# Attention and convolution in one block with shared buffers, and GpSimd's low pass without its wait for the next group's pairs

## The edit

Both blocks become one. The convolution's tiles and banks are allocated first, and attention's tiles are views of them and of the decoder's, so neither has to end before the other begins. The epilogue of batch 6 runs earlier, that of batch 7 is written out by tile. While it runs, VectorE, ScalarE and GpSimd make the pairs of groups 0 and 1 for the other seven batches; those of batch 7 follow alone, their low half on VectorE. The decoding of the first third is put among this work, that of the second into the convolution's groups 3 and 4. GpSimd's low pass of a group waits for its high half alone.

```diff
--- before.py
+++ after.py
@@ -80,10 +80,12 @@
             cT = sb("ctx_transposed", [P, KC, B, S], F32, mid)
-            attention(nc, X, vT, cT, tab, x, ctx_in, ctx_t, tables, wc, bc, wd, bd, wo, bo, skip, qk_rows, kpad, t_rows, s_rows)
             weights = Decoder(nc, mid, packed, scales)
             norm = Norm(nc, mid)
-            mixing(nc, X, vT, cT, tab, weights, norm, t_rows, s_rows)
+            with ExitStack() as early:
+                mix = Mixing(nc, early, vT, cT, weights, t_rows, s_rows)
+                attention_and_mixing(nc, X, vT, cT, tab, x, ctx_in, ctx_t, tables, wc, bc, wd, bd, wo, bo, skip, qk_rows, kpad,
+                                     t_rows, s_rows, weights, norm, mix)
...
-    FIRST, LAST = -31, HEADS + 20
+    FIRST, LAST = -31, HEADS + 3
...
-            for table in (self.PRO, self.EPI if b < B - 1 else self.EPI_END):
+            for table in (self.PRO, self.EPI if b < B - 2 else self.EPI_END if b < B - 1 else {}):
...
+        kv32, kv_hi, kv_lo, z, toe = mix.kv32, mix.kv_hi, mix.kv_lo, mix.z, mix.toe
+        s32 = weights.s32[:].rearrange("p c e o n -> p (c e o n)")
+        wqk_hi, wqk_lo = (kv_hi[:, 0, h * 2 * D:(h + 1) * 2 * D] for h in range(2))
+        wc_hi, wc_lo = (chunks_of(kv_lo[:, 0, h * D:(h + 1) * D]) for h in range(2))
+        wv_hi, wv_lo = (kv_lo[:, 0, (2 + h) * D:(3 + h) * D] for h in range(2))
+        wo_hi, wo_lo = (chunks_of(z[:, 1, h * 2 * D:(h + 1) * 2 * D].bitcast(F16)) for h in range(2))
...
+        xn = kv32[:, 0, 0:TT * D].rearrange("p (t d) -> p t d", t=TT)
+        xn2 = s32[:, 0:TT * D].rearrange("p (t d) -> p t d", t=TT)
+        xT_hi, xT_lo = (chunks_of(kv32[:, 0, (2 + h) * D:(3 + h) * D].bitcast(F16)) for h in range(2))
+        c32, csw = (toe[:, 0, h].bitcast(F32) for h in range(2))
+        c_hi, c_lo = (toe[:, 1, h].rearrange("p (r s) -> p r s", r=2) for h in range(2))
...
+        stack = [a.rearrange("p (a j s) -> p a j s", a=2, j=QUAD) for a in (kv_hi[:, 1], kv_hi[:, 2], kv_lo[:, 1], kv_lo[:, 2])]
...
+        p32 = kv32[:, 1].rearrange("p (r t s) -> p r t s", r=PR, t=TT)
+        p_hi, p_lo = (z[:, 0, h * 2 * D:(h + 1) * 2 * D].bitcast(F16).rearrange("p (r t s) -> p r t s", r=PR, t=TT) for h in range(2))
...
+        pS, pST = [mix.bank(0, 0), mix.bank(0, 1)], [mix.bank(0, 2), mix.bank(0, 3)]
+        pO, pU = [mix.bank(1, 0), mix.bank(1, 1)], [mix.bank(1, 2), mix.bank(1, 3)]
...
-                sp.wait_ge(s_cT, 16 * KC)
+                sp.wait_ge(s_rows, 16 * ROW_PARTS)
+                sp.wait_ge(s_c, B)
+                mix.load_toeplitz(sp, 0)
+                weights.load(sp, 0, 0)
+                product(sp, "qk", LAST_B, QPB - 1)
+                product(sp, "v", LAST_B, TT - 1)
+                mix.load_toeplitz(sp, 1)
+                sp.wait_ge(s_sk, LAST_B * TT)
+                weights.load(sp, 0, 1)
+                sp.wait_ge(s_end, E_WO1)
+                mix.load_toeplitz(sp, 2)
+                sp.wait_ge(s_sk, B * TT)
+                weights.load(sp, 0, 2)
+                mix.sync(sp)
...
+                product(pool, "c", LAST_B, 0)
+                product(pool, "v", LAST_B, TT - 1)
+                mix.low_of_others(pool, 0)
+                last_power(0)
+                pool.wait_ge(s_st, HEADS)
+                mix.low_of_others(pool, 1)
+                last_power(1)
+                add_skip(LAST_B, 0)
+                mix.low(pool, 2)
+                add_skip(LAST_B, 1)
+                for g in range(3, XG):
+                    mix.low(pool, g)
+                pool.wait_ge(s_end, E_SK1)
+                for c in range(FIRST_THIRDS):
+                    weights.sums(pool, 0, 0, c, True)
...
+                pe.wait_ge(s_on, QUADS)
+                last_oT(0).then_inc(s_end, 1)
+                last_oT(1).then_inc(s_end, 1)
+                last_wo(0).then_inc(s_end, 1)
+                last_wo(1).then_inc(s_end, 1)
+                pe.wait_ge(s_xn2, 1)
+                transposes(chunks_of(pU[0]), xn2[:, 0, :]).then_inc(s_end, 1)
+                pe.wait_ge(s_vn, LAST_B * TT + 1)
+                nc.tensor.matmul(pO[0], group, skp[:, 0, :], start=True, stop=True).then_inc(s_end, 1)
+                pe.wait_ge(s_mx, HEADS)
+                pe.wait_ge(s_nmc, QUADS)
+                pe.wait_ge(s_e, HEADS)
+                for c in range(KC):
+                    mix.convolve(pe, 0, c)
+                pe.wait_ge(s_xn2, 2)
+                transposes(chunks_of(pU[1]), xn2[:, 1, :]).then_inc(s_end, 1)
+                pe.wait_ge(s_vn, LAST_B * TT + 2)
+                pe.wait_ge(s_vT, LAST_B * TT + 1)
+                nc.tensor.matmul(pU[0], group, skp[:, 1, :], start=True, stop=True).then_inc(s_end, 1)
+                pe.wait_ge(s_sk, LAST_B * TT + 1)
+                mix.convolve(pe, 1, 0)
+                pe.wait_ge(s_x1, B * TT)
+                mix.convolve(pe, 1, 1)
+                pe.wait_ge(s_sk, B * TT)
+                mix.convolve(pe, 1, 2)
+                pe.wait_ge(s_vT, B * TT)
+                mix.convolve(pe, 1, 3)
+                for g in range(2, XG):
+                    for c in range(KC):
+                        mix.convolve(pe, g, c)
...
+                last_oT_high(0)
+                act.wait_ge(s_pv, HEADS)
+                last_oT_high(1)
+                product(act, "qk", LAST_B, QPB - 1)
+                mix.high_of_others(act, 0)
+                act.wait_ge(s_st, HEADS)
+                mix.high_of_others(act, 1)
+                last_vT_copy(0)
+                mix.high_of_last(act, 0)
+                mix.high_of_last(act, 1)
+                mix.high(act, 2)
+                last_vT_copy(1)
+                for g in range(3, XG):
+                    mix.high(act, g)
...
+                dve.wait_ge(s_cT, 16 * KC)
+                dve.wait_ge(s_vT, LAST_B * TT)
+                product(dve, "c", LAST_B, 0)
+                mix.pairs_of_others(0)
+                last_oT_low(0)
+                last_oT_low(1)
+                dve.wait_ge(s_pl, HEADS)
+                mix.pairs_of_others(1)
+                last_add(0)
+                written(attention_moments(LAST_B, 0))
+                last_variance(0)
+                product(dve, "qk", LAST_B, QPB - 1)
+                product(dve, "v", LAST_B, TT - 1)
+                written(weights.bits(dve, 0, 0))
+                last_norm(0)
+                last_add(1)
+                written(attention_moments(LAST_B, 1))
+                dve.wait_ge(s_vT, LAST_B * TT + 1)
+                mix.pairs_of_last(0)
+                mix.pairs_of_last(1)
+                mix.low_of_last(dve, 0)
+                mix.low_of_last(dve, 1)
+                last_variance(1)
+                last_skip_term(0)
+                mix.pairs(dve, 2)
+                last_norm(1)
+                written(weights.values())
+                weights.scaled(0, 0)
+                last_skip_term(1)
+                mix.weigh(dve, 0)
+                mix.pairs(dve, 3)
+                for g in range(1, XG):
+                    if g + 3 < XG:
+                        if g + 3 == XG // TT:
+                            dve.wait_ge(s_vT, B * TT)
+                        mix.pairs(dve, g + 3)
+                    if g == 3:
+                        written(weights.bits(dve, 0, 1))
+                    if g == 4:
+                        written(weights.values())
+                        weights.scaled(0, 1)
+                    mix.sums(dve, g - 1)
+                    mix.weigh(dve, g)
+                mix.sums(dve, XG - 1)
...
-                @block.gpsimd
-                def _(pool):
-                    for g in range(XG):
-                        pool.wait_ge(s_kvhi, g + 1)
-                        pool.wait_ge(s_kv, min(g + 2, XG))
-                        nc.gpsimd.tensor_tensor(kv_lo[:, g % KR], kv32[:, g % 2], kv_hi[:, g % KR],
-                                                ALU.subtract).then_inc(s_kvlo, 1)
...
-                    pairs(0)
-                    pairs(1)
-                    pairs(2)
-                    for g in range(XG - 1):
-                        if g + 3 < XG:
-                            pairs(g + 3)
-                        if g:
-                            sums(g - 1)
-                        weigh(g)
-                    sums(XG - 2)
-                    written = counted(dve, s_first, 0)
-                    for c in range(FIRST_THIRDS):
-                        written(weights.bits(dve, 0, c))
-                        written(weights.values())
-                        weights.scaled(0, c)
-                        if c == 0:
-                            weigh(XG - 1)
-                    sums(XG - 1)
...
+    def convolve(self, pe, g, c):
+        r = g % 2
+        if c == 0:
+            pe.wait_ge(self.s_toe[g % self.TR], 16 * (g // self.TR + 1))
+            if g < self.EARLY:
+                pe.wait_ge(self.s_mainlo, g + 1)
+            pe.wait_ge(self.s_kvlo, g + 1)
+        if g > 1:
```

(154 more changed lines are left out.)

220 lines of the change are left out of this document (87 added, 133 removed).

## The computation

```python
x = x + attn(layernorm(x), W_c, b_c, W_d, b_d, W_o, b_o)
x = x + mix(layernorm(x), k, bias, ctx, ctx, 8)
x = x + ffn(layernorm(x), gate, up, down)        # 4-bit codes with scales, MLP_DIM 4096

def mix(v, k, bias, x1, x2, num_heads):          # B, D, L = 8, 256, 512; H = 32 groups of 8 positions
    kv = vr[:, :, :, None, :] * x2r[:, :, None, :, :]
    y = irfft(rfft(kv, n=2 * L) * rfft(k, n=2 * L)[None, :, None, None, :], n=2 * L)[..., :L]
    y = y + kv * skip
    return einsum('bhijl,bhil->bhjl', y, x1r)
```

## Baseline

| what | value |
|---|---|
| time, median of 3 (lowest to highest) | 1585.8 us (1582.96 to 1587.35) |
| profiled execution | 1585.99 us, span 1584.2 us, mean granted clock 0.961 |
| busy over the span | PE 1435.8, DVE 1388.0, ACT 574.4, POOL 462.3 us |
| 300 to 340 us | PE 31.09, DVE 26.51, ACT 24.65, POOL 27.34 us busy |
| 340 to 367 us | PE 9.74, DVE 12.17, ACT 5.61, POOL 7.29 us busy, granted clock 0.72 |
| 367 to 470 us | PE 102.90, DVE 96.67, POOL 61.97 us busy, granted clock 0.97 |
| 470 to 584 us | PE 109.41, DVE 113.83, POOL 66.80 us busy, granted clock 1.00 |
| pairs_lo on POOL, 32 times | 4058/4080/4092 ns (min, median, max) |
| pairs on DVE, 32 times | 2280/2284/2293 ns |
| pairs_hi on ACT | 1.91 us |
| two thirds decoded on DVE at the end of the second block | 578.13 to 581.46 and 583.72 to 587.57 us |
| last sum of the convolution | 587.57 us, 2.28 us |
| first matmul of the feed-forward block | 590.97 us |

### Its profile

One profiled execution on the slowest core, in us unless ns is written; L12 is line 12 of the kernel. 1 busy time (PEld: TensorE's weight loads), 2 busy tenths in 40 slices (PEclk: granted clock), 3 DMA queues, 4 the chain that ended last, 5 costly groups with the idle time before them and its releaser, 6 DMA issues.

```text
span 1584.2 us, 27207 instructions
## 1 busy us (share of the span) xinstructions
PE 1435.8 (91%) x10976; PEld 980.1 (62%) x10976; DVE 1388.0 (88%) x2007; ACT 574.4 (36%) x910; POOL 462.3 (29%) x353
## 2 busy tenths in 40 slices
PE   4778878967999976789999999999999999999998
PEld 2545656633444435557777777777777777777775
DVE  5878989756999997779999999999999999999975
ACT  3756767732222215522322323222222232232221
POOL 3545656645666643401001001011110100100100
PEclk8889999988999988899999999999999999999999
DMA  7556743302111100001000000010010100000002
GB/s 257 151 167 177 210 125 103 96 13 80 40 42 40 40 25 16 27 14 41 28 27 28 27 28 28 28 31 24 29 39 22 33 28 28 27 28 28 1 1 107
DMA packets 69205, 90.40 MB, mean 57 GB/s; under 512 B 5684, under 2 KB 38964, under 8 KB 68568
## 3 DMA queue, kind: packets, MB, share of 16 engines
q1 hardware_dynamic: 61680, 69.77, 14.3%
q10 hardware_dynamic: 7400, 18.89, 4.4%
HBM read 61.31 MB, written 27.26 MB: 56 GB/s over the span
## 4 chain that ended last, share of the span: by engine, by line
PE 56%; DVE 4%; issue 1%; ACT 1%; POOL 0%; DVEq 0%; ACTq 0%; POOLq 0%
PE ff_p_down L1334 20%; PE ff_p_a L1327 10%; PE ff_p_b L1327 10%; PE ff_p_c L1327 10%; PE ff_p_xT L1327 5%; DVE residual L1589 1%; DVE ff_gate_up L1600 1%; DVE ctx_transposed L1596 1%; DVE residual L1573 0%; DVE ff_gate_up L1637 0%; DVE ff_w_lo L1244 0%; DVE ff_stats L922 0%; DVE ff_w_lo L1246 0%; DVE ctx_transposed L1642 0%; ACT ff_xn L972 0%
## 5 line engine op out<-in xcount | busy, mean ns | idle before, releaser
L1489 ACT ACTIVATE ff_gate_up<-ff_gate_up 128x512 f32<-128x512 f32 x128 | 80.7, 630 | 496.1 <-DVE ff_gate_up L1600 496.1
L886 POOL TENSOR_TENSOR weight_sums<-weights 128x256 f32<-128x256 f32 x32 | 29.4, 920 | 733.1 <-DVE weights L873 733.1
L1041 PE MATMUL p_conv<-pairs_hi,toeplitz_halves 128*128 128x512 f16 x640 | 194.8, 382 | 11.7 <-POOL pairs_lo L1060 11.4
L1334 PE MATMUL ff_p_down<-ff_down_hi,norm_t 128*128 128x512 f16 x512 | 195.6, 382 | 8.2 <-DVE ctx_transposed L1642 6.1
L1334 PE MATMUL ff_p_down<-ff_down_lo,norm_t 128*128 128x512 f16 x512 | 195.4, 382 | 0.0
L1334 PE MATMUL ff_p_down<-ff_down_hi,ctx_transposed 128*128 128x512 f16 x512 | 195.2, 381 | 0.0
L344 POOL TENSOR_TENSOR p_lo<-p,p_hi 128x512 f16<-128x512 f32 x128 | 152.9, 1198 | 127.9 <-ACT p_hi L583 127.7
L1589 DVE SCALAR_TENSOR_TENSOR residual<-ff_p_down,residual 128x512 f32<-128x512 f32 x256 | 163.4, 678 | 0.9 <-PE ff_p_down L1334 0.9
L1060 POOL TENSOR_TENSOR pairs_lo<-pairs,pairs_hi 128x2048 f16<-128x2048 f32 x32 | 130.5, 4080 | 82.2 <-DVE pairs L1072 82.2
L1327 PE MATMUL ff_p_b<-norm_t,ff_w_hi 128*128 128x256 f16 x528 | 143.9, 273 | 0.0
L1327 PE MATMUL ff_p_b<-ctx_transposed,ff_w_hi 128*128 128x256 f16 x528 | 143.9, 273 | 0.0
(11 more groups left out here) (201 smaller groups left out, 3643.3 us busy)
## 6 DMA issues: line engine op xcount, KB each, us to landing
qk_rows<-qk SPq DMA_DIRECT2D x96, 128.0 KB, 2.0
qk_stacked<-qk_rows SPq DMA_DIRECT2D x64, 192.0 KB, 2.9
codes<-packed SPq DMA_DIRECT2D x48, 256.0 KB
code_scales<-scales SPq DMA_DIRECT2D x48, 256.0 KB
toeplitz_rows<-norm_t ACTq DMA_DIRECT2D x16, 640.0 KB, 5.1
toeplitz_halves<-toeplitz_rows SPq DMA_DIRECT2D x32, 256.0 KB, 3.1
ctx_natural<-ctx_natural_in ACTq DMA_DIRECT2D x8, 512.0 KB, 3.9
ctx_transposed<-ctx_t ACTq DMA_DIRECT2D x4, 1024.0 KB, 7.2
```

Source lines behind the costliest of these rows:

```text
L886: pool_.tensor_tensor(s1, a21, a22, ALU.add).then_inc(self.s_s1, 1)
L1041: last = nc.tensor.matmul(pY[r][:, c * PAIRS:(c + 1) * PAIRS], toe[:, g % TR, half, cols], v_[:, g % KR, pairs_of], start=(n == 0), stop=( ...
L1334: last = nc.tensor.matmul(down_bank(g, tb, t)[:], h16(h_, tb, n)[:, t * P:(t + 1) * P], w_[:, r, n, :], start=(n == 0 and m == 0), stop=(n ...
L1489: nc.scalar.activation(cc[:, n, 0], cc[:, n, 0], ACT.Gelu_apprx_tanh, scale=GU_OUT).then_inc(s_gelu, 1)
```

## Forecast, written ahead of the run

The prediction took VectorE to set the convolution's pace, about 6.7 us a group. 20 us saved against 29 lost gave 9 us lost, taken as 6 because half speed might not hold throughout: 1592 us, range 1568 to 1603.

## Measured

Slower: a run takes 1.9% more time than it did.

| | median | lowest to highest | runs |
|---|---|---|---|
| before | 1584.38 us | 1581.59 to 1587.35 | 4 |
| after | 1612.99 us | 1607.28 to 1616.56 | 4 |

The change makes the kernel slower by 28.6 us: the ratio is 1.0192, with a 95% interval of 1.0149 to 1.0236. The profiled execution of the changed kernel took 1609.53 us, its span is 1607.7 us.

The account below looks back on a forecast made before the run.

Parts of the forecast that it names:

- That the low pass would fall on the pairs, and cost time: Convolution groups: low pass starts 2.0 us after the pairs end, next pairs at 4.4 us, 1.6 us of pass left.
- How the overlap costs: Convolution's pairs beside GpSimd's low pass: 1.05 us more of VectorE a group, 29 us (23 to 34) over 28 groups.
- half speed: Pairs beside a low pass: contention slows VectorE to half, as read from the skip product, 1.52 us against 0.75.
- What the merging saves: Boundary between attention and convolution, with the decoding: together 20 us saved, 16 to 24.
- an earlier first product: Start of the convolution: most pairs made beside the last batch's chain, first product at 350 instead of 367.1, 17 us earlier.
- the decoding: Moved out of attention's end: costs VectorE about the same elsewhere, less some 1.7 us that fits into idle time.
- the block boundary: Between attention and convolution: having one block instead of two saves a little, no separate figure given.
- The sum: Whole kernel: 20 us saved against 29 lost, net 9 us lost, taken as 6; slower had 0.48.
- The way to the other side: Convolution's pairs, with broadcast views as operands, hardly slowed by GpSimd; the 20 us stand alone: 1566 us; faster had 0.33.

Follow-up runs that it names:

- the two-block kernel: The kernel before with only GpSimd's wait for the next group's pairs taken away; 1621.62 us, ratio 1.0275 (1.0239 to 1.0311).

## Afterwards

### Why the kernel got slower by 28.6 us, and where the prediction went wrong

**The main cause.** Without the wait for the next group's pairs, GpSimd's low pass of a group starts as soon as the high half is there, and so it is still running when VectorE comes to the next pairs. A pairs instruction reads both operands from SBUF; while a low pass runs it does nothing, and then takes nearly its whole time: it ends 2.14 us after the low pass, 3.85 us after its start, instead of 2.28. VectorE has no slack in the convolution (busy 245.62 of the 246 us from 371 to 617), so a group takes 8.24 us instead of 6.65. With nothing but the wait put back in the changed kernel it took 1581.19 us, the same as the kernel before beside it (1579.59; ratio 1.0008, 0.9976 to 1.0040); with nothing but the wait taken away in the kernel before, the time rose by 42.0 us (ratio 1.0275, 1.0239 to 1.0311).

**That the low pass would fall on the pairs, and cost time.** Right: the prediction read from the timeline that the low pass would start 2.0 us after the pairs' end and the next pairs at 4.4 us, which leaves about 1.7 us of the pass (it wrote 1.6). In the trace after, with the previous pairs' end one group before 555.14, at 546.90, they are 2.0 (548.93) and 4.4 us (551.29), and 1.71 us are left.

**How the overlap costs.** Wrong. The prediction took a skip product of VectorE, 1.52 us under attention's low passes against 0.75 alone, as half speed for the time of the overlap; it stretched the 1.6 us of low pass that it counted as left to 2.1, and came to 1.05 us a group. No row shows the 2.1: at half speed for both engines 1.6 us of low pass would last 3.2, and the price would be 1.6. The price alone doesn't tell sharing from waiting, then, but the traces do. The low pass beside the pairs takes 4.07 us, as before, so GpSimd isn't slowed. And pairs that came up with 0.25, 1.71 and 3.61 us of a low pass left took 2.40, 3.85 and 5.75 us: what was left, and then 2.14 or 2.15 us. The skip product is the same thing on short passes (1.16 us undisturbed, back to back): the pass that ran when it came up (327.10) ended at 328.08, it ended at 328.62, and the pass behind that took 1.60 us. With the low pass issued as four instructions the pairs took 3.18 us and the kernel 1594.01 us: VectorE gets its turn at the end of a quarter.

The Trainium skill ("SBUF — State Buffer", section "SBUF: two separate sides") states this rule: a VectorE instruction with two SBUF inputs and a GpSimd instruction that reads SBUF need the same pair of ports, the one that starts first has it for its whole instruction, and the other "fully blocks". The trace agrees: every pairs instruction of a whole group that comes up during a low pass ends 2.14 or 2.15 us after it. The section "Who interferes with whom" of the same page states that an instruction of VectorE with at most one SBUF input doesn't contend with GpSimd, outside VectorE's 2-port modes. That fits the sum and the weighing: in the kernel before both lie beside a low pass, 2.28 us and 2.35 us for two, and they take as long where none runs.

**What the merging saves.** Wrong: 20 us were forecast, 17 of them for an earlier first product and the rest for the decoding and the block boundary. With the wait in place the merging is worth nothing (1581.19 against 1579.59 us). Three terms make this up in the traces. First, from attention's last low pass to the first product there are 21.1 us instead of 34.6, so 13.5 us are won; of what was overlooked there, the second set of early pairs waited for a low pass (5.60 us instead of 2.22 for the same four instructions of the first set), and an extraction of bits as well (3.79 us instead of 0.42):

```profile
333.44 2.22 DVE L1283 TENSOR_TENSOR pairs<-norm_t,ctx_transposed 128x448 f32<-128x448 f32 x4
...
336.94 5.60 DVE L1283 TENSOR_TENSOR pairs<-norm_t,ctx_transposed 128x448 f32<-128x448 f32 x4
...
345.31 3.79 DVE L1055 TENSOR_SCALAR magnitude_and_sign_bits<-codes_and_scales 128x512 uint16<-128x512 uint16 x1
...
338.06 4.00 POOL L1269 TENSOR_TENSOR pairs_lo<-pairs,pairs_hi 128x1792 f16<-128x1792 f32 x1 [5.82 <-ACT pairs_hi L1254]
...
345.12 3.71 POOL L1269 TENSOR_TENSOR pairs_lo<-pairs,pairs_hi 128x1792 f16<-128x1792 f32 x1
```

Second, the epilogue of batch 6 had to move into attention's last heads. The prediction passed over that line; alone in the kernel before it made the stretch up to the first product 6.5 us longer and the kernel 0.39% slower (0.15 to 0.63%). Third, with the wait in place the stretch from the first product to the feed-forward block is 231.7 us instead of 223.9, where the prediction had a small gain: work of the last batch and the decoding stand in it, some of it against low passes (a scaling of 4.98 us instead of 1.22). The sum, -13.5 + 6 + 7.8, is zero within a microsecond, and the measured ratio of the merged kernel with the wait, 1.0008 (0.9976 to 1.0040), allows no gain of 20 us, which would be 0.987. Of the third term the traces show the parts; they were not taken away one by one.

**The sum.** The prediction set 29 us of loss against 20 of gain and took 6 in the end, since the half speed might not hold for all of the overlap. It did not, and the true price, 1.57 us instead of 1.05, was higher and not lower. How the 28.6 us divide depends on the order. Merged first, nothing is gained, and the removal of the wait then costs about 30 us (1.0192 against 1.0008 of the time before). With the wait removed first, 42.0 us are lost, and the merging then gives back about 13 (1.0275 against 1.0192). In the first order the forecast gain alone puts the time outside the range; in the second the loss was 13 us too small and the gain 7 too large. That the removal costs about 30 us in the merged kernel, where 29 were forecast, is luck: the price of a collision was a third too low, and other things make up for it. The removal costs less there than the 42.0 us for two reasons in the traces. The pairs grow by 40.3 us in all instead of 50.1: in 24 groups they wait 1.57 us instead of in 27, and one long wait of over 3 us stands where the two-block kernel has two. And the merged kernel with the wait loses 7.7 us of idle VectorE and 3.8 us of a blocked scaling that it doesn't lose without, against 3.9 us of another blocked instruction. The direction was right, because the loss was rightly put above the gain.

**The way to the other side.** The prediction named it as pairs that GpSimd hardly slows because their operands are broadcast views. They are held up like the skip product: broadcast operands do not spare them.

### What to carry to other kernels

A wait that no data needs can be there to keep two engines apart: before it is removed, read from the timeline which instruction will run beside which, and whether the two shut each other out. A duration that doubles beside short instructions isn't yet half speed: look where the end of the one lies against the end of the other, and take the price of a long instruction by its remaining length. And where stages are merged, count what must move to make room, not only the gap that closes.

### What was not expected of the hardware

- The exclusion is for one instruction, and an engine that stands waiting comes in between two instructions of the other: with the low pass issued in four, beside quarters of about 1.15 us the pairs waited 0.9 us (3.18 instead of 2.28), beside a whole pass of 4.07 us 1.57 us.
- It works in both directions. GpSimd's addition to the residual, 1.27 us alone, took 3.24 us when VectorE's pairs had started just ahead of it:

```profile
354.30 2.28 DVE L1283 TENSOR_TENSOR pairs<-norm_t,ctx_transposed 128x2048 f32<-128x2048 f32 x1
...
354.46 3.24 POOL L376 TENSOR_TENSOR residual<-residual,skip_product 128x512 f32<-128x512 f32 x1
```

- VectorE's operation with a scalar and only one tensor operand (TENSOR_SCALAR in the profile) is shut out as well: 3.79 us instead of 0.42 on 16-bit integers, under a low pass. The Trainium skill ("SBUF — State Buffer", section "Who interferes with whom") names this operation among those that can enter a mode with two ports and so contend, when their operands meet the conditions; the trace agrees with that number.
